# Attention with a maximum pass: the sum over the first 1024 keys moves from TensorE's products with ones to ScalarE, and the maximum product leads in each step

## The chip, the cores and the metric

The kernel runs on one core of a Trainium2 chip. The metric is the time of one launch on the device in microseconds (us); of several runs the median counts. A profile is one execution of the program, taken by the hardware profiler. The engines are TensorE (PE, its weight loads PEld), VectorE (DVE), ScalarE (ACT), GpSimd (POOL) and SyncE (SP, which here issues the transfers).

## The reference, cut to what matters

One transformer layer over 4096 tokens of width 512: attention with 16 query heads of 32 and one shared key/value head, then a routed feed-forward network. The change concerns the attention alone.

```python
q = q * cos + _rotate_half(q) * sin
k = k * cos + _rotate_half(k) * sin
scores = jnp.matmul(q, jnp.swapaxes(k, -1, -2)) * hd ** (-0.5)
attn = jax.nn.softmax(scores, axis=-1)
out = jnp.matmul(attn, v)
```

Everything is float32. For each head and each of the 4096 queries, the softmax runs over all 4096 keys.

## The kernel before

The program has four stages one after the other: projections, attention, routing with the shared network, experts. The attention stage is 128 *units*, one for each block of 512 queries (8 blocks) and head (16). The first and the last block are written out, the six between them are a hardware loop on every engine.

A unit does two things side by side.

The *maximum pass* is for a unit one or two ahead: for each of four query tiles of 128 queries and each of eight chunks of 512 keys, TensorE forms a product with queries on the partitions (`max_product`, line 648, tile ps_max, four banks). VectorE reduces each to 128 maxima (`reduce_chunk`, line 739). After the 32nd, `split_maxima` (lines 743 to 749) takes the maximum over the eight chunks in small reductions, negates it and splits it into two rounded parts, which SP moves into two extra rows of the query operand q_ext (`place_maxima`). A product may go into a bank when the one four before it has been reduced (max_done).

The *score pass* is for the unit itself: 32 key tiles of 128 keys, each a product with keys on the partitions (`score`, line 655, tile ps_s, a ring of three banks); the extra rows subtract the query's maximum in the same product. ScalarE takes the exponential (line 634) into one of 16 buffers *probs*, each of two key tiles. TensorE weighs the values with them in groups of four buffers (`weigh_group`, line 663): products with 32 columns, four of them side by side in the four column groups of the array.

The sums of the weights are formed in two places. GpSimd adds the first eleven buffers together, in ten additions of 128x1024 (line 586). In the next unit `add_weights` (line 676) sums the remaining ten key tiles and GpSimd's two halves over the partitions, by twelve products with a block of ones. ScalarE copies the unit's weighed values out of PSUM (`copy_acc`, line 603, before step 2's exponentials) and the sums as well (`copy_sums`, line 611). SP moves both so that four heads share 128 partitions (`move`, four transfers each). Once for four units VectorE merges the four column groups' parts (line 757), adds up and inverts the sums; SP spreads the inverses over partitions by way of DRAM (`spread_inverses`, five transfers with a wait between), and VectorE multiplies (line 769). In units 2 to 5 of a block TensorE also projects a tile of the block before (line 682).

The order on each engine is written out by hand. A unit has 16 steps j of two score products and two maximum products. The maximum pass runs LEAD = 7 steps and a unit ahead, so that step 1, 5, 9 and 13 of a unit form the first two products of a query tile; behind just these steps stands a weighing group, and behind that of step 5 the products with ones. ps_s's ring has an extra turn for the sums. A buffer of *probs* is written again only when GpSimd and TensorE have read it (pool_step, group_weighed).

## Time and profile before

| | |
|---|---|
| median of three runs | 4821.15 us (4818.14 to 4821.82) |
| profiled execution | 4813.21 us, span 4811.5 us |
| PE busy | 4537.0 us, 94% of the span |
| PEld busy | 2716.6 us, 56% |
| DVE busy | 3174.6 us, 66% |
| ACT busy | 2399.4 us, 50% |
| POOL busy | 3344.1 us, 70% |
| mean granted TensorE clock | 0.971 of full speed |

The span is the time from the first to the last instruction in the profile. The shares are means over four stages with different limits: the attention stage, from 325 to 3771 us, is the one that the change touches. Matmuls are pipelined: the duration of one runs on beyond the start of the next, so the interval between two starts is the cost of one in a stream. The same holds for the other engines' short instructions. A DVE instruction that waits for nothing starts before the end that the record gives for the one before.

### The profile page before, as it was taken

To read this page: it belongs to the slowest core of one execution; us is meant where nothing else is said; L and a number is where in the kernel's file an instruction comes from. 1 tells how busy PE (TensorE), PEld (TensorE's weight loads), DVE (VectorE), ACT (ScalarE), POOL (GpSimd) and SP (SyncE) were. 2 spreads that over 40 slices of the span, in tenths; PEclk is the share of its full clock that TensorE was granted. 3 is DMA by queue.
4 is the path that set the end of the run, shared out by engine and by line. 5 is a ranking of instruction groups with operands and counts; after the bars stand their busy time and mean duration, and the time that the engine had idled before them with its cause. 6 is when DMAs were issued, how large, how long until landed. Compare 5 with 4: busy or idle time off the path is not lost. (4 is left out here: it accounts for less than half of the span.)

```text
span 4811.5 us, 79875 instructions
## 1 busy us (share of the span) xinstructions
PE 4537.0 (94%) x23064; PEld 2716.6 (56%) x23064; DVE 3174.6 (66%) x5606; ACT 2399.4 (50%) x4818; POOL 3344.1 (70%) x1734
## 2 busy tenths in 40 slices
PE   6889999999999999999999999999999759998887
PEld 4546666666666566666666665666666224333655
DVE  4468887787788778878887887888788352221111
ACT  1326666666566666666665665666566420000111
POOL 1339998898899889888988998899889338200111
PEclk9979999999999999999999999999999889999988
DMA  4221110100010010001100100100010231111444
GB/s 154 87 72 43 39 45 24 38 22 24 21 37 23 20 37 23 22 21 37 25 20 19 41 23 20 37 23 23 21 37 19 77 112 46 35 35 60 144 144 116
DMA packets 206438, 224.74 MB, mean 47 GB/s; under 512 B 100221, under 2 KB 116605, under 8 KB 205504
## 3 DMA queue, kind: packets, MB, share of 16 engines
q1 hardware_dynamic: 189584, 195.10, 13.8%
q0 software_dynamic: 14848, 17.12, 1.6%
q10 hardware_dynamic: 1584, 7.47, 0.4%
q8 instruction: 194, 3.18, 0.3%
q14 instruction: 228, 1.87, 0.1%
HBM read 124.31 MB, written 86.07 MB: 44 GB/s over the span
## 5 line engine op out<-in xcount | busy, mean ns | idle before, releaser
L586 POOL TENSOR_TENSOR pool_sum<-pool_sum,probs 128x1024 f32<-128x1024 f32 x1152 | 2755.0, 2391 | 243.7 <-ACT probs L634 151.3
L739 DVE TENSOR_REDUCE chunk_max<-ps_max 128x1 f32<-128x512 f32 x4096 | 2509.4, 682 | 576.7 <-PE ps_max L648 575.7
L634 ACT ACTIVATE probs<-ps_s 128x512 f32<-128x512 f32 x4096 | 2066.6, 624 | 605.7 <-PE ps_s L655 605.5
L655 PE MATMUL ps_s<-q_ext,k_ext 98*128 98x512 f32 x4096 | 1707.4, 417 | 17.3 <-issue 15.9
L648 PE MATMUL ps_max<-k_ext,q_ext 96*128 96x512 f32 x4096 | 1649.3, 405 | 14.5 <-DVE chunk_max L739 9.7
L648 PEld LDWEIGHTS ps_max<-k_ext,q_ext 96*128 96x128 f32 x4096 | 1267.8, 310 | 168.6 <-DVE chunk_max L739 28.0
L655 PEld LDWEIGHTS ps_s<-q_ext,k_ext 98*128 98x128 f32 x4096 | 777.9, 190 | 473.1 <-issue 450.9
L663 PE MATMUL ps_acc<-probs,v_ext 128*32 128x512 f32 x8192 | 990.2, 601 | 1.0 <-ACT probs L634 1.0
L663 PEld LDWEIGHTS ps_acc<-probs,v_ext 128*32 128x32 f32 x8192 | 214.4, 109 | 441.0 <-issue 439.7
L586 POOL TENSOR_TENSOR pool_sum<-probs 128x1024 f32<-128x1024 f32 x128 | 304.0, 2375 | 178.8 <-ACT probs L634 178.6
L676 PE MATMUL ps_s<-probs,v_ext 128*32 128x512 f32 x2560 | 351.3, 592 | 0.0
L611 ACT ACTIVATE sum_copy<-ps_s 128x512 f32<-128x512 f32 x128 | 76.5, 597 | 496.9 <-PE ps_s L676 469.5
L1191 ACT ACTIVATE sig<-ps_g 128x512 f32<-128x512 f32 (+1 forms) x48 | 28.6, 596 | 432.8 <-PE ps_g L1207 432.8
L676 PEld LDWEIGHTS ps_s<-probs,v_ext 128*32 128x32 f32 x2560 | 96.4, 110 | 229.8 <-issue 229.5
L1334 POOL MEMSET nothing<- 128x2 int32 x1 | 0.1, 100 | 320.1 <-POOLq L1099 320.1
L1319 POOL TENSOR_TENSOR add_to<-slot_rows,nothing 128x2 int32<-128x2 int32 x16 | 3.0, 186 | 286.1 <-DVE e_out L1438 275.6
L1217 PE MATMUL ps_d<-sw_dn,mid 128*128 128x512 f32 (+1 forms) x384 | 184.6, 628 | 17.7 <-DVE mid L1241 17.7
L1207 PE MATMUL ps_g<-h_all,sw_in 128*128 x384 | 175.2, 599 | 18.1 <-PEq L853 18.1
L203 POOL TENSOR_TENSOR early<-by_cos,by_sin 128x256 f32<-128x256 f32 x64 | 46.9, 733 | 200.7 <-DVE by_sin L380 200.7
L292 PE MATMUL ps_qkv<-w_attn_sb,h_t 128*128 128x64 f32 (+1 forms) x512 | 152.7, 442 | 24.9 <-ACT h_t L223 24.9
L603 ACT ACTIVATE acc_copy<-ps_acc 128x512 f32<-128x512 f32 x128 | 76.5, 598 | 189.3 <-PE ps_acc L663 179.2
L757 DVE TENSOR_REDUCE weighed<-acc_parts 128x256 f32<-128x1024 f32 x64 | 126.9, 2024 | 41.3 <-DMA acc_parts<-acc_copy 41.3
(173 smaller groups left out, 2539.6 us busy)
## 6 DMA issues: line engine op xcount, KB each, us to landing
acc_parts<-acc_copy SPq DMA_DIRECT2D x512, 64.0 KB, 2.0
q_ext<-q_part SPq DMA_DIRECT2D x384, 64.0 KB, 1.8
q_part<-early SPq DMA_DIRECT2D x16, 1024.0 KB, 5.6
wg<-in_L_ffn_w_gate_dram SPq DMA_DIRECT2D x16, 704.0 KB, 5.2
wu<-in_L_ffn_w_up_dram SPq DMA_DIRECT2D x16, 704.0 KB, 9.7
x_row<-x SPq DMA_DIRECT2D x34, 256.0 KB, 2.7
xg<-blank SPq DMA_DIRECT2D x16, 529.0 KB, 3.1
slot_rows<-xg SPq DMA_DIRECT2D x16, 529.0 KB, 3.8
```

Of the source, the lines that this page charges most:

```text
L292: last = pe.matmul(ps_qkv[n][:, lo:hi], h_t[n][:, k, :], w_sb[:, k, lo:hi], start=(k == 0), stop=(k == KC - 1))
L586: pool.tensor_tensor(pool_sum[n][:, :], before[:, :], probs[i][:, :], ALU.add).then_inc(pool_step, 1)
L603: act.activation(acc_copy[n][:, :], ps_acc[:, :], ACT.Copy).then_inc(acc_copied, 1)
L634: act.activation(probs[j][:, m * BLK:(m + 1) * BLK], ps_s[:, place_of(kt, first), :], ACT.Exp, scale=SCALE).then_inc(exp_done, 1)
L648: pe.matmul(ps_max[:, i % 4, :], q_ext[n][0:QROWS, :].rearrange("r (p j) -> r p j", j=TPB)[:, :, j], k_ext[0:QROWS, part * BLK:(part + 1) ...
L655: pe.matmul(ps_s[:, place_of(kt, first), :], k_ext[:, kt * P:(kt + 1) * P], q_ext[v][:, :], start=True, stop=True).then_inc(s_done, 1)
L663: last = pe.matmul(ps_acc[HD * c:HD * (c + 1), :], v_ext[:, kt, 0:HD], probs[kt // 2][:, (kt % 2) * BLK:(kt % 2 + 1) * BLK], start=(g == 0 ...
L676: last = pe.matmul(ps_s[HD * c:HD * (c + 1), place, :], v_ext[:, 0, HD:2 * HD], moving, start=(i < 4), stop=(i >= len(halves) - 4))
L739: ve.tensor_reduce(chunk_max[n][:, i // CHUNKS, i % CHUNKS:i % CHUNKS + 1], ps_max[:, i % 4, :], AX.X, ALU.max).then_inc(max_done, 1)
L757: ve.tensor_reduce(weighed[:, at], acc_parts[:, :, at].rearrange("p c n -> p n c"), AX.X, ALU.add).then_inc(acc_merged, 1)
L1207: last = pe.matmul(bank[:, :], w_in[:, k, at:at + P], h_all[:, k, bass.ds(b * BLK, BLK)], start=(k == 0), stop=(k == KC - 1))
L1217: last = pe.matmul(ps_d[j % 2][:, :], mid[0:M, f, j * P:(j + 1) * P], w_dn[0:M, f, :], start=(f == 0), stop=(f == FT))
```

## The change

ScalarE sums the weights of the first two chunks (1024 keys) of each query tile straight from the maximum products, while they lie in ps_max's banks 0 and 1: an exponential with the maximum of these 1024 keys as bias, of which only the sum over the row is kept. VectorE reduces the two chunks in one instruction of 1024 elements; that maximum is the bias. The product that would overwrite the two banks (the fifth and the sixth of a tile) now waits for ScalarE's sum (`free_bank`). Later a factor, exp(first maximum - maximum), rescales the sum; SP moves sum and factor, and GpSimd multiplies them into a fifth part of the sums.

GpSimd still makes ten additions, over buffers 4 to 14 in place of 0 to 10. Buffer 15 and GpSimd's two halves are left for the products with ones, one round of four in place of three rounds; they move from step 5 to step 9.

In each step the order of TensorE's products becomes maximum, score, maximum, score.

With it: VectorE's merge goes in four pieces at four steps into double buffers, the multiplication by the inverses goes from VectorE to GpSimd's queue (after its fifth addition in each group's second unit), and SP's spreading of the inverses goes from the end of a group's first unit to its second, ahead of the maxima.

```diff
-SUM_VISIT = 5
+SUM_VISIT = 9
-POOL_PAIRS = 11
+COUNT_STEP = 5
+POOL_FIRST = 4
+POOL_LAST = 14
+POOL_STEPS = POOL_LAST - POOL_FIRST
+REDUCES = 28
+POOL_SCALES = 5
-MERGES = {(0, 5): (0, 1), (0, 9): (2,), (1, 5): (3,)}
+MERGES = {(0, 5): (0,), (0, 9): (1,), (0, 13): (2,), (1, 1): (4,), (1, 5): (3,)}
...
+            def move_first(u, v, n, g):
+                sp.wait_ge(factor_ready, u + 1)
+                for k, src in enumerate((first_sum[n], factor[n])):
+                    sp.dma_start(first_parts[g][v * HD:(v + 1) * HD, k, :], src[:, :]).then_inc(first_moved[n], 16)
...
-                    finish(u - 1, before, 1 - n, sum_event(u - 1) + 1)
+                    turn_before = (s - 1) // HPI % 2
+                    move_acc(u - 1, before, 1 - n, turn_before)
+                if v == 1 and not (isinstance(u, int) and u == 1):
+                    spread_inverses(b * TURNS + s // HPI)
                 if not (last and s == H - 1):
                     place_maxima(u + 1, (v + 1) % HPI, 1 - n)
-                if v == 0 and not (isinstance(u, int) and u == 0):
-                    spread_inverses(b * TURNS + s // HPI)
+                    move_first(u + 1, (v + 1) % HPI, 1 - n, (s + 1) // HPI % 2)
+                if not first:
+                    move_sums(before, 1 - n, turn_before, sum_event(u - 1) + 1)
...
+            def sum_first(u, n, t, moved):
+                act.wait_ge(max_done, u * REDUCES + t * (CHUNKS - 1) + 1)
+                act.activation(first_bias[t % 2][:, :], chunk_max[n][:, t, 0:1], ACT.Copy, scale=-SCALE).then_inc(bias_ready, 1)
+                if moved is not None:
+                    act.wait_ge(first_moved[n], 32 * moved)
+                act.wait_ge(bias_ready, u * TPB + t + 1)
+                act.activation(unused[:, :], ps_max[:, 0:2, :].rearrange("p a n -> p (a n)"), ACT.Exp, bias=first_bias[t % 2][:, :],
+                               scale=SCALE, accum_out=first_sum[n][:, t:t + 1]).then_inc(first_summed, 1)
+
+            def find_factor(u, n):
+                act.wait_ge(below_ready, u + 1)
+                act.activation(factor[n][:, :], below[n][:, :], ACT.Exp, scale=SCALE).then_inc(factor_ready, 1)
...
+                    if j == PAIRS - LEAD + 1 and not (last and s == H - 1):
+                        find_factor(u + 1, 1 - n)
...
+                    if j % GP == VISIT and not (last and s + ahead >= H):
...
+                        sum_first(u + ahead, m, jj // GP, moved)
...
+            def free_bank(u, i):
+                if 0 <= (i - 4) % CHUNKS < 2:
+                    pe.wait_ge(first_summed, u * TPB + (i - 4) // CHUNKS + 1)
+                else:
+                    pe.wait_ge(max_done, u * REDUCES + reduced(i - 4))
...
-                halves = [probs[kt // 2][:, (kt % 2) * BLK:(kt % 2 + 1) * BLK] for kt in range(2 * POOL_PAIRS, KT)]
+                halves = [probs[kt // 2][:, (kt % 2) * BLK:(kt % 2 + 1) * BLK] for kt in range(2 * POOL_LAST + 2, KT)]
...
-                    score(u, v, 2 * j, first)
...
                     for m in range(2):
-                        if m:
-                            score(u, v, 2 * j + 1, first)
                         if maxima:
...
-                            pe.wait_ge(max_done, (u + 1) * KT + 2 * (j + LEAD) + m - 3)
+                            free_bank(u + ahead, 2 * jj + m)
                             max_product((v + ahead) % HPI, 2 * jj + m)
+                        score(u, v, 2 * j + m, first)
...
+                if part < 2:
+                    ve.tensor_reduce(chunk_max[n][:, t, 0:1], ps_max[:, 0:2, :].rearrange("p a n -> p (a n)"), AX.X, ALU.max).then_inc(max_done, 1)
```

## Rows read from the trace of the kernel before

**Rows 1.** Windows: stretch, length, busy time (instructions) by engine, granted clock, DMA share, GB/s.

```profile
2002.00:2028.00 26.00, 26.00 (x156) 16.31 (x152) 20.16 (x37) 17.08 (x34) 23.87 (x11) 1.00 0.08 20
...
2040.00:2044.00 4.00, 4.00 (x12) 2.42 (x16) 2.52 (x4) 2.39 (x4) 0.20 (x1) 0.50 0.03 8
```

**Rows 2.** Timeline of VectorE, last instruction of three units' maxima: start, duration, idle before.

```profile
2332.60 0.16 DVE L749 TENSOR_REDUCE max_parts<-neg_pair 128x4 f32<-128x8 f32 x1
...
2358.51 0.16 DVE L749 TENSOR_REDUCE max_parts<-neg_pair 128x4 f32<-128x8 f32 x1
...
2384.64 0.16 DVE L749 TENSOR_REDUCE max_parts<-neg_pair 128x4 f32<-128x8 f32 x1
```

**Rows 3.** Timeline of TensorE's products, one burst of a unit.

```profile
2002.67 0.50 PE L655 MATMUL ps_s<-q_ext,k_ext 98*128 98x512 f32 x1
2003.01 0.40 PE L648 MATMUL ps_max<-k_ext,q_ext 96*128 96x512 f32 x1
...
2006.32 0.40 PE L648 MATMUL ps_max<-k_ext,q_ext 96*128 96x512 f32 x1
...
2008.51 0.50 PE L655 MATMUL ps_s<-q_ext,k_ext 98*128 98x512 f32 x1
```

**Rows 4.** Timeline of TensorE's weight loads, from the products with ones on.

```profile
2020.07 0.13 PEld L676 LDWEIGHTS ps_s<-probs,v_ext 128*32 128x32 f32 x4 [0.30 <-issue]
...
2021.79 0.12 PEld L676 LDWEIGHTS ps_s<-probs,v_ext 128*32 128x32 f32 x2 [0.30 <-issue]
...
2022.76 0.19 PEld L655 LDWEIGHTS ps_s<-q_ext,k_ext 98*128 98x128 f32 x1 [0.84 <-issue]
2022.87 0.31 PEld L648 LDWEIGHTS ps_max<-k_ext,q_ext 96*128 96x128 f32 x1
```

**Rows 5.** Groups of ScalarE's instructions by line and shape: busy us, mean ns | idle.

```profile
L634 ACT ACTIVATE probs<-ps_s 128x512 f32<-128x512 f32 x4096 | 2066.6, 624 | 605.7 <-PE ps_s L655 605.5
...
L223 ACT ACTIVATE h_t<-ps_t,mod_cols 128x128 f32<-128x128 f32 x128 | 47.9, 463 | 26.3 <-PE ps_t L275 26.3
...
L1362 ACT ACTIVATE esig<-ps_gu 128x256 f32<-128x256 f32 x32 | 12.3, 384 | 171.6 <-PE ps_gu L1390 171.6
...
L638 ACT ACTIVATE exp_warm<-blank 128x1 f32<-128x1 f32 x1 | 0.2, 203 | 0.0
```

**Rows 6.** Timeline of ScalarE in one unit.

```profile
2003.21 4.03 ACT L634 ACTIVATE probs<-ps_s 128x512 f32<-128x512 f32 x8 [1.71 <-PE ps_s L655]
...
2014.56 0.60 ACT L603 ACTIVATE acc_copy<-ps_acc 128x512 f32<-128x512 f32 x1 [1.49 <-PE ps_acc L663]
2015.05 4.02 ACT L634 ACTIVATE probs<-ps_s 128x512 f32<-128x512 f32 x8
```

**Rows 7.** Timeline of VectorE, one unit, and the merge of another.

```profile
2001.34 0.19 DVE L746 TENSOR_REDUCE max_parts<-chunk_max 128x4 fp32r<-128x32 f32 x1
...
2001.84 1.29 DVE L739 TENSOR_REDUCE chunk_max<-ps_max 128x1 f32<-128x512 f32 x2
2003.45 4.88 DVE L739 TENSOR_REDUCE chunk_max<-ps_max 128x1 f32<-128x512 f32 x8 [0.32 <-PE ps_max L648]
2009.29 4.88 DVE L739 TENSOR_REDUCE chunk_max<-ps_max 128x1 f32<-128x512 f32 x8 [0.96 <-PE ps_max L648]
...
2051.54 3.98 DVE L757 TENSOR_REDUCE weighed<-acc_parts 128x256 f32<-128x1024 f32 x2
```

**Rows 8.** Timeline of SP's issues, the accumulators' move.

```profile
2015.18 2.48 SPq L526 DMA_DIRECT2D acc_parts<-acc_copy  x4
```

**Rows 9.** DMA issues: count, KB each, median us from issue to landing.

```profile
acc_parts<-acc_copy SPq DMA_DIRECT2D x512, 64.0 KB, 2.0
```

**Rows 10.** Timeline of GpSimd, additions without a pause.

```profile
1997.69 14.72 POOL L586 TENSOR_TENSOR pool_sum<-pool_sum,probs 128x1024 f32<-128x1024 f32 x6
```

**Rows 11.** Groups of GpSimd's instructions by line and shape.

```profile
L203 POOL TENSOR_TENSOR early<-by_cos,by_sin 128x256 f32<-128x256 f32 x64 | 46.9, 733 | 200.7 <-DVE by_sin L380 200.7
```

**Rows 12.** Timeline of TensorE, where the loop over blocks turns.

```profile
2039.74 0.79 PE L655 MATMUL ps_s<-q_ext,k_ext 98*128 98x512 f32 x1 [3.20 <-issue]
```

More of the change, by code:

```diff
@@ L465, in attention_phase @@
         inv_stored, inv_spread = sem("inv_stored"), sem("inv_spread")
+        bias_ready, first_summed, below_ready, factor_ready = (sem(n) for n in ("bias_ready", "first_summed", "below_ready", "factor_ready"))
+        first_moved, first_scaled = [sem(f"first_moved{n}") for n in range(2)], sem("first_scaled")
         o_done, x2_ready, vstep = sem("o_done"), sem("x2_ready"), sem("vstep2")
@@ L621, in unit @@
                 halves[1 - n] = b * (H // 2) + (s - 1 - (1 - n)) // 2
-                group = b * TURNS + s // HPI if s % HPI == 1 and not (isinstance(b, int) and b == 0 and s == 1) else None
+                group = b * TURNS + s // HPI if s % HPI == 1 and not (isinstance(b, int) and b == 0 and s <= 1 + HPI) else None
                 for j in range(PAIRS):
@@ L635, in unit @@
                                        ACT.Exp, scale=SCALE).then_inc(exp_done, 1)
+                    ahead, jj = (1, j + LEAD) if j < PAIRS - LEAD else (2, j + LEAD - PAIRS)
+                    if j % GP == VISIT and not (last and s + ahead >= H):
+                        w, m = s + ahead, (n + ahead) % 2
+                        moved = None
+                        if jj == 0 and not (isinstance(b, int) and b == 0 and w < 2):
+                            moved = b * (H // 2) + (w - m) // 2
+                        sum_first(u + ahead, m, jj // GP, moved)
             act.wait_ge(blank_zero, 1)
             act.activation(exp_warm[:, :], blank[:, 0, 0:1], ACT.Exp)
+            for t in range(TPB):
+                sum_first(0, 0, t, None)
+            find_factor(0, 0)
+            for t in range(LEAD // GP + 1):
+                sum_first(1, 1, t, None)
             by_blocks(act, unit)
@@ L746, in split_maxima @@
                 ve.tensor_reduce(max_parts[n][:, 0, :], chunk_max[n][:, :, :], AX.X, ALU.max, negate=True)
[L747 to L754 removed]
+                ve.tensor_reduce(neg_parts[:, :, 0], chunk_max[n][:, :, :], AX.X, ALU.max, negate=True)
@@ new lines, in split_maxima, with merge_acc @@
+                ve.tensor_reduce(neg_parts[:, :, 2], chunk_max[n][:, :, 0:1], AX.X, ALU.max)
+                chain.step(ve.tensor_reduce(neg_parts[:, :, 1].bitcast(F32R), chunk_max[n][:, :, :], AX.X, ALU.max))
+                ve.tensor_reduce(max_parts[n][:, 1, :].bitcast(F32), neg_parts[:, :, 0:2], AX.X, ALU.add).then_inc(parts_ready, 1)
+                ve.tensor_reduce(below[n][:, :], neg_parts[:, :, 0::2], AX.X, ALU.add).then_inc(below_ready, 1)
+            def merge_acc(group, g, i):
+                at = slice(i * P, (i + 1) * P)
+                if i == 0:
@@ L755, in merge_acc @@
                     for n in range(2):
                         ve.wait_ge(acc_moved[n], 128 * (group + 1))
-                ve.tensor_reduce(weighed[:, at], acc_parts[:, :, at].rearrange("p c n -> p n c"), AX.X, ALU.add).then_inc(acc_merged, 1)
-            def invert(group):
+                    if not (isinstance(group, int) and group == 0):
+                        ve.wait_ge(att_ready, group)
+                ve.tensor_reduce(weighed[:, at], acc_parts[g][:, :, at].rearrange("p c n -> p n c"), AX.X, ALU.add).then_inc(acc_merged, 1)
@@ L761, in invert @@
+            def invert(group, g):
                 for n in range(2):
                     ve.wait_ge(sum_moved[n], 128 * (group + 1))
[L763 removed]
+                ve.wait_ge(first_scaled, group + 1)
+                ve.tensor_reduce(sums[:, :], sum_parts[g][:, :, :].rearrange("p c n -> p n c"), AX.X, ALU.add).then_inc(sum_merged, 1)
                 ve.wait_ge(sum_merged, group + 1)
@@ L834, in _ @@
             group = NB * TURNS - 1
-            merge_acc(group, 0)
-            merge_acc(group, 1)
-            invert(group)
-            ve.wait_ge(acc_merged, 2 * (group + 1))
+            for i in range(TPB):
+                merge_acc(group, (TURNS - 1) % 2, i)
+            invert(group, (TURNS - 1) % 2)
+            ve.wait_ge(acc_merged, TPB * (group + 1))
             ve.wait_ge(inv_spread, 16 * HPI * (group + 1))
```

109 lines of the change are left out of this document (66 added, 43 removed).

## The prediction

> **What bounds the kernel now.** I read the table of windows first, to see which engine has no idle time in the attention stage. In a stretch of one unit TensorE is busy for all 26.00 us at full granted clock, the others are not [rows 1]. Then the timeline of VectorE: the closing instruction of the maxima comes once a unit, so its starts are a ruler. Units repeat every 25.91 us, and one whose step 5 holds both halves of the merge takes 26.13 [rows 2]. Averaged with one merge unit in four a unit is 25.95 us, and there are 128.
>
> Then TensorE's timeline. Four pairs of steps and one weighing group make a *burst*: score at 2002.67, the next product 0.34 later, then one every 0.236 us ((2006.32 - 2003.01)/14), then the weighing group, next burst at 2008.51, so 5.84 us [rows 3]. Four bursts are 23.36; the ones-products add the remaining 2.55. Nothing in this chain waits: TensorE's own instruction stream is the bound, so an instruction taken out of it is time, until another engine cannot follow.
>
> **Change, part 1: fewer ones-products (TensorE).** Twelve per unit become four. They issue in sets of four weight loads, two sets to a round of four products; from 2020.07 to 2021.79 four sets pass, 1.72 us [rows 4]. Two of three rounds go, four sets: **-1.72 us a unit**. TensorE alone would then need 25.91 - 1.72 = 24.19.
>
> **Part 2: the maximum product leads.** In mid-burst the order of two alternating products costs nothing: the interval is the same in both directions [rows 3]. After a weighing group, though, the first weight load is not covered. The score's load takes 0.19 us, the maximum product's 0.31, with as many columns (its stationary operand is strided, line 648) [rows 4]. At least nothing is lost (if the part not covered is the same), at most 0.12 us, four times a unit: 0 to 0.48. I take the middle, **+0.24 us**, since the next product is 0.34 after the score instead of 0.236, so only part of the 0.19 shows.
>
> The Trainium skill, "TensorE: Matmul & The Clock Gate", section "LDWEIGHTS (loading the stationary operand)", says that a weight load's time goes by the number of its columns. Here it does not: 0.31 against 0.19 with 128 columns each [rows 4]. By that rule the +0.24 would be 0 and the forecast some 31 us lower.
>
> **Part 3: ACT's new work and the return of the banks.** Per query tile ACT gets a 128x1 copy (0.20, the row of the warm-up), a wait for its own copy, and an exponential over 1024 elements with a bias operand and an accumulated sum. No row shows the last. From 256 elements (0.384) to 512 (0.624) is 0.24 per 256, so 1024 need 1.10; the row with two operand columns (0.463 for 128 elements, where the line gives 0.264) makes one operand 0.10 [rows 5]. So 1.2 at most by these rows, 1.10 at least; I take 1.15, and 1.05 until the next can start (exponentials follow every 0.50 although each takes 0.62 [rows 5, 6]). Reading out the sum lies between 0 and one more small instruction, 0.20; I take 0.1.
>
> Products 4 and 5 of a tile now wait for that sum (free_bank), with the scores queued behind them. A plain burst, zero at its leading product: the reductions of chunks 2 to 7 start 0.44 after their product and follow every 0.61, so the joint reduction starts at 4.10. It has twice the elements; a little under two intervals, 1.2, is its upper bound and what I take (at least one interval, 0.6) [rows 7]. It ends at 5.3. ACT has finished its eight exponentials (4.03 us, from 0.8: the first starts 0.54 after the burst's first score [rows 3, 6]) at 4.9, so: copy from 5.4, exponential from 5.6, sum out at 6.8 to 6.95. Product 4 wants to go at 5.84 + 1.05 = 6.9. Late by 0 to 0.1: **+0.05** a unit, as half the bursts have a longer slack.
>
> Two bursts of four don't have it, because ACT copies a result of 0.5 us in them:
> - After step 1 the sum holds ACT until 6.75, 0.9 into the next burst. Then comes the accumulator copy, 0.5 [rows 6], and only at 1.4 the first exponential, which was at 0.8. The scores' ring has three banks: score 3, wanted at 1.75, needs exponential 0 done (1.4 + 0.62 + 0.06 = 2.1). From there TensorE runs at ACT's 0.50 instead of two products' 0.47. Score 7 goes at 4.1, wanted 3.65: 0.45 late.
> - At step 8 VectorE's six small reductions stand before the joint one (four are 0.50 now [rows 7], so 0.7), at step 9 one round of ones follows (+0.86). The sum ends about 0.75 into the next burst, find_factor 0.15 and copy_sums 0.5 follow, the exponentials again start at 1.4: 0.45 late.
>
> ACT gains about 0.05 in either where the lead of part 2 lengthens the burst before, so **+0.85 us** a unit. The bounds: 0.4 if the sum's readout is free and the exponential takes 1.05, 1.1 at the other ends.
>
> **Parts hidden.** VectorE saves four starts of reductions and adds two small ones; its merge in four pieces of 1.0 us (two halves are 3.98 now [rows 7]) stands where it has 0.96 idle, after the joint reduction. The first piece may wait for the accumulators' DMAs: the copy is 0.6 later than now, four issues are 2.48, landing 2.0 [rows 8, 9], against a step that reaches the merge at about the same time as now. That gives back what the old merge cost (26.13 - 25.91 in one unit of four [rows 2]), so 0 is taken for both; between -0.05 and +0.15 a unit. POOL: the same ten additions, every 2.45 us (14.72/6), 24.53 a unit [rows 10]. It takes over the scaling (128x512: between the 0.73 of 256 elements and the 2.45 of 1024 [rows 10, 11], about 1.3) and a tiny product (under 0.3) once in four units: 24.95, still under the new 25.3. Its last addition ends some 9 us into the next unit, the ones-products at step 9 come at 15. SP: the five issues of the inverses, with their wait of 2 us, now stand ahead of the maxima's two, at 8 to 13.5 us into a unit; the maxima are there at 14.5 and used at 25. The two new issues and the sums' four end near 21. Nothing waits for SP. The lead-in: each of its six tiles waits for ACT once, +2 us in all; the tail loses two rounds like any unit.
>
> **Sum.** -1.72 + 0.24 + 0.05 + 0.85 = -0.58 us a unit; 128 units: -74; lead-in +2: -72. The profiled execution took 4813.2, so 4741; the median of the runs stands 8 above it: **4749 us**.
>
> **Rivals.**
> 1. *ACT keeps up and POOL becomes the floor.* If the stalls of the two copy bursts mostly vanish (a shorter sum, exponentials that start earlier), TensorE's 24.2 to 24.4 lies under POOL's 24.95. Then a unit loses 25.95 - 24.95 = 1.0: -128 + 2, 4695. For it: every term of part 3 is a few tenths, and ACT is free 8.8 us a unit (32 exponentials of 0.50 and two copies are 17.1). Against it: the copies stand directly behind the sum in ACT's queue. Where POOL catches up in the units with an output projection, it goes to 4650.
> 2. *Slower: the summing exponential is dearer than its rows.* Place: ACT's queue, four times a unit. Each extra e delays both copy bursts by e and the other two by about half, 3e a unit. From e = 0.2 the gain of 0.58 is gone; at e = 0.3 a unit is 25.95 + 0.32 and the time 4749 + 128 x 0.9 = 4864. For it: no accumulated sum is in the trace, and it may be an instruction with a wait of its own, each at least 0.20 here. Against it: I have already put 0.1 there, and no ACT row of 128x1 costs more than that 0.20.
> 3. *The change does what it says and moves nothing.* Full cost of the lead (0.48) and stalls of 1.2, as when each stalled product also shows its 0.31 load: 4821. For it: loads wait with their products, so each stall can uncover one. Against it: it needs nearly all upper ends together.
>
> A fall of TensorE's clock is not among them: after 3.20 us without work it is seen at its half level [rows 12, 1], but no stall above lasts over half a microsecond.
>
> **Numbers.** Forecast 0.54, rival 1 0.23, rival 2 0.14, rival 3 0.09. A measurement of this kernel can tell about 0.2%, 10 us, from no change. Faster 0.77 (forecast and rival 1), same 0.09 (rival 3), slower 0.14. The forecast's own range, stalls 0.4 to 1.1 and lead 0 to 0.48, is 4690 to 4800. The range for 8 in 10 reaches down to rival 1 with POOL catching up, 4650, and up over rival 3 to 4825; the most of rival 2 and the best of rival 1 are left out.
>
> **What would show it.** The ones-products: a third of the matmul records. The ruler of VectorE's closing instruction at 25.2 to 25.5 us. TensorE idle, or at a 0.50 pace, in the bursts from steps 2 and 10, ended by ACT's probabilities; little idle before products 4 and 5. The first product after a weighing group: next one 0.34 to 0.46 later. The summing exponential 1.1 to 1.2 us, with or without a second record. It is wrong if the products wait for first_summed in every burst (rival 2), or if POOL has no idle time left and TensorE waits for pool_sum (rival 1).

## The result, and the profile after

The changed kernel takes **4756.2 us** (median; 4749.8 to 4760.5), the kernel before 4821.5 beside it: a ratio of 0.9864, 95% interval 0.9848 to 0.9880. The forecast was 4749 us. The profiled execution took 4760.5 us, its span is 4758.7.

First the window of one unit, to set against the 2002 window of [rows 1]: stretch, length, busy time (instructions) of PE, PEld, DVE, ACT, POOL, granted clock, DMA share, GB/s.

```profile
2317.00:2343.00 26.00, 26.00 (x141) 16.38 (x140) 21.78 (x38) 23.34 (x50) 24.83 (x12) 1.00 0.10 21
```

TensorE is still busy throughout, but with 141 products where there were 156. ScalarE went from 17.1 to 23.3 us, GpSimd from 23.9 to 24.8. A second bound has moved close, and the sum of busy time does not say which of them sets the end. The ruler of [rows 2], VectorE's closing instruction, now line 841:

```profile
2294.29 0.16 DVE L841 TENSOR_REDUCE max_parts<-neg_parts 128x4 f32<-128x8 f32 x1
...
2319.50 0.16 DVE L841 TENSOR_REDUCE max_parts<-neg_parts 128x4 f32<-128x8 f32 x1
...
2344.71 0.16 DVE L841 TENSOR_REDUCE max_parts<-neg_parts 128x4 f32<-128x8 f32 x1
```

A unit takes 25.21 us, before 25.91. Now two bursts of one unit in TensorE's timeline, to set against [rows 3]: a plain one from 2327.68, and the one with the accumulator copy from 2333.63. Shown are the leading maximum product, then scores 0, 3 and 7 of each.

```profile
2327.68 0.62 PE L729 MATMUL ps_max<-k_ext,q_ext 96*128 96x512 f32 x1
2328.14 0.40 PE L744 MATMUL ps_s<-q_ext,k_ext 98*128 98x512 f32 x1
...
2329.56 0.40 PE L744 MATMUL ps_s<-q_ext,k_ext 98*128 98x512 f32 x1
...
2331.44 0.40 PE L744 MATMUL ps_s<-q_ext,k_ext 98*128 98x512 f32 x1
...
2333.63 0.63 PE L729 MATMUL ps_max<-k_ext,q_ext 96*128 96x512 f32 x1
2334.09 0.40 PE L744 MATMUL ps_s<-q_ext,k_ext 98*128 98x512 f32 x1
...
2335.65 0.50 PE L744 MATMUL ps_s<-q_ext,k_ext 98*128 98x512 f32 x1
...
2337.69 0.40 PE L744 MATMUL ps_s<-q_ext,k_ext 98*128 98x512 f32 x1
...
2339.87 0.62 PE L729 MATMUL ps_max<-k_ext,q_ext 96*128 96x512 f32 x1
```

After a weighing group the next product follows 0.46 us later, before 0.34 [rows 3]. The plain burst takes 5.95 (before 5.84). In the copy burst score 3 goes at 2.02, in the plain one at 1.88; score 7 at 4.06 against 3.76; the burst takes 6.24, 0.29 more. The burst with the sums' copy takes 6.21, from 2321.47 in the same timeline. ScalarE beside the second burst, to set against [rows 6], and the two new groups, to set against [rows 5]:

```profile
2333.18 0.20 ACT L674 ACTIVATE first_bias<-chunk_max 128x1 f32<-128x1 f32 x1 [0.58 <-DVE chunk_max L828]
2333.42 1.11 ACT L678 ACTIVATE unused<-ps_max,first_bias 128x1024 f32<-128x1024 f32 x1
2334.43 0.19 ACT L678 ACTIVATION_READ_ACCUMULATOR unused<-ps_max,first_bias 128x1 f32 x1
2334.52 0.59 ACT L654 ACTIVATE acc_copy<-ps_acc 128x512 f32<-128x512 f32 x1
2335.00 4.01 ACT L703 ACTIVATE probs<-ps_s 128x512 f32<-128x512 f32 x8
2339.15 0.20 ACT L674 ACTIVATE first_bias<-chunk_max 128x1 f32<-128x1 f32 x1
```

```profile
L678 ACT ACTIVATE unused<-ps_max,first_bias 128x1024 f32<-128x1024 f32 x512 | 570.4, 1114 | 19.2 <-ACT first_bias L674 1.0
L678 ACT ACTIVATION_READ_ACCUMULATOR unused<-ps_max,first_bias 128x1 f32 x512 | 98.5, 192 | 0.0
```

The sum begins when VectorE's joint reduction ends. The accumulator copy then stands between the sum and the eight exponentials, and the first of these starts 1.37 us into the burst (2335.00 - 2333.63).

**The account.** From the first ruler mark to the last lie 127 intervals: 3413.6 us before, 3335.0 after, -78.7. The first of them is 3.7 us longer (25.7, before 22.1), as the last two of the lead-in's six tiles lie in it; the other 126 give -82.3, 0.65 each. The lead-in is longer: the first mark stands at 325.7 instead of 318.4, and as the first maximum product also started 2.1 us later, the lead-in up to this mark is +5.1. From the last mark to the gate product of the next stage it was 73.4 us and is 81.7: +8.3. The sum is -65.3, and so is the difference of the medians. The two profiles differ by less (52.7), as stages that the change does not touch were some 12 us longer in the second one.

### The profile page after: what moved, and what is told of

The parts are those of the page before. It is cut to its first block and busy times, and to the rows that moved or that the text cites. A ratio compares the mean times of both kernels' runs of the same rounds, so it can differ in the third digit from the quotient of the medians.

```text
span 4758.7 us, 77123 instructions
## 1 busy us (share of the span) xinstructions
PE 4464.6 (94%) x21016; PEld 2643.2 (56%) x21016; DVE 3126.3 (66%) x5383; ACT 3099.6 (65%) x6482; POOL 3378.5 (71%) x1797
## 5 line engine op out<-in xcount | busy, mean ns | idle before, releaser
L830 DVE TENSOR_REDUCE chunk_max<-ps_max 128x1 f32<-128x512 f32 x3072 | 1888.1, 682 | 528.8 <-PE ps_max L729 528.4
L729 PE MATMUL ps_max<-k_ext,q_ext 96*128 96x512 f32 x4096 | 1787.8, 438 | 44.1 <-ACT unused L678 22.7
L744 PE MATMUL ps_s<-q_ext,k_ext 98*128 98x512 f32 x4096 | 1679.5, 411 | 1.2 <-ACT probs L703 1.0
L744 PEld LDWEIGHTS ps_s<-q_ext,k_ext 98*128 98x128 f32 x4096 | 789.3, 193 | 144.4 <-ACT probs L703 34.5
L828 DVE TENSOR_REDUCE chunk_max<-ps_max 128x1 f32<-128x1024 f32 x512 | 623.0, 1217 | 5.0 <-PE ps_max L729 3.9
L678 ACT ACTIVATE unused<-ps_max,first_bias 128x1024 f32<-128x1024 f32 x512 | 570.4, 1114 | 19.2 <-ACT first_bias L674 1.0
L674 ACT ACTIVATE first_bias<-chunk_max 128x1 f32<-128x1 f32 x512 | 104.0, 203 | 325.8 <-DVE chunk_max L828 303.8
L852 DVE TENSOR_REDUCE weighed<-acc_parts 128x128 f32<-128x512 f32 x128 | 137.2, 1074 | 47.6 <-issue 44.0
L1454 ACT ACTIVATE esig<-ps_gu 128x256 f32<-128x256 f32 (+1 forms) x48 | 18.3, 382 | 224.5 <-PE ps_gu L1482 224.5
```

Source lines behind the costliest of these rows:

```text
L678: act.activation(unused[:, :], ps_max[:, 0:2, :].rearrange("p a n -> p (a n)"), ACT.Exp, bias=first_bias[t % 2][:, :], scale=SCALE, accum_ ...
L729: pe.matmul(ps_max[:, i % 4, :], q_ext[n][0:QROWS, :].rearrange("r (p j) -> r p j", j=TPB)[:, :, j], k_ext[0:QROWS, part * BLK:(part + 1) ...
L744: pe.matmul(ps_s[:, place_of(kt, first), :], k_ext[:, kt * P:(kt + 1) * P], q_ext[v][:, :], start=True, stop=True).then_inc(s_done, 1)
L828: ve.tensor_reduce(chunk_max[n][:, t, 0:1], ps_max[:, 0:2, :].rearrange("p a n -> p (a n)"), AX.X, ALU.max).then_inc(max_done, 1)
L830: ve.tensor_reduce(chunk_max[n][:, t, part - 1:part], ps_max[:, i % 4, :], AX.X, ALU.max).then_inc(max_done, 1)
L852: ve.tensor_reduce(weighed[:, at], acc_parts[g][:, :, at].rearrange("p c n -> p n c"), AX.X, ALU.add).then_inc(acc_merged, 1)
```

## The experiments

The theory after the first look: TensorE's stream sets a unit, plus the lateness of ScalarE in the two copy bursts; the lead of the maximum product costs more than forecast and buys more than forecast. Every run's common unit is the ruler's, as above. The kernel before took 4823.5, 4828.4 and 4831.5 us beside the three sets of four runs, so differences of a few us are better read from the ruler and the trace.

| kernel | us | ratio to before, 95% | common unit |
|---|---|---|---|
| changed | 4756.2 | 0.9864 (0.9848 to 0.9880) | 25.22 |
| lead alone (on before) | 4871.8 | 1.0101 (1.0084 to 1.0118) | 26.31 |
| score leads | 4845.7 | 1.0045 (1.0029 to 1.0062) | 25.94 |
| longer sum | 4826.7 | 1.0008 (0.9999 to 1.0018) | 25.77 |
| half sum | 4681.4 | 0.9699 (0.9683 to 0.9715) | 24.63 |
| half sum, score leads | 4730.8 | 0.9793 (0.9773 to 0.9813) | 25.09 |
| two rounds | 4827.8 | 0.9997 (0.9986 to 1.0007) | 25.80 |
| contiguous | 4735.9 | 0.9807 (0.9791 to 0.9823) | 24.98 |
| late copy | 4828.6 | 1.0004 (0.9994 to 1.0014) | 25.01, many 27 to 28 |
| late copy in part | 4747.4 | 0.9826 (0.9806 to 0.9847) | 25.02 |
| short tail | 4750.5 | 0.9839 (0.9823 to 0.9856) | 25.22 |
| best a (three edits) | 4716.2 | 0.9767 (0.9748 to 0.9786) | 24.6 to 25.0 |
| best b (four edits) | 4708.2 | 0.9752 (0.9733 to 0.9771) | 24.6 to 25.0 |

### What the lead costs: on the kernel before, alone

```diff
-                    score(u, v, 2 * j, first)
                     for m in range(2):
-                        if m:
-                            score(u, v, 2 * j + 1, first)
                         if maxima:
                             max_product((v + ahead) % HPI, 2 * jj + m)
+                        score(u, v, 2 * j + m, first)
```

> The kernel before with one part of the change alone: in each pair of a step the maximum product is issued ahead of the score product. Theory (from the trace of after, where a weighing group followed by a maximum product takes 0.46 us against 0.34 for one followed by a score product): the load of the maximum product's stationary operand is never covered behind a weighing group, so the full difference of the two loads, 0.12 us, is paid in each of 4 groups a unit: 0.48 us times 128 units = +61 us, 4882 us. The prediction's own term was half of that, +31 us, 4852. Rival: the load is covered and the order costs nothing, 4821.

Measured: 4871.8 us, the unit 26.31 against 25.91, **+0.40 us**. The first two products of a burst and the start of the next, in TensorE's timeline of this run:

```profile
2316.72 0.63 PE L648 MATMUL ps_max<-k_ext,q_ext 96*128 96x512 f32 x1
2317.18 0.41 PE L655 MATMUL ps_s<-q_ext,k_ext 98*128 98x512 f32 x1
...
2322.67 0.63 PE L648 MATMUL ps_max<-k_ext,q_ext 96*128 96x512 f32 x1
```

No summing exists here, and the interval after the weighing group is 0.46 as in the changed kernel. So the cost belongs to the load. It is nearly the upper bound of the prediction's 0 to 0.48, not its middle.

### What the lead buys: the score leads again

```diff
                     for m in range(2):
+                        score(u, v, 2 * j + m, first)
                         if maxima:
...
                             max_product((v + ahead) % HPI, 2 * jj + m)
-                        score(u, v, 2 * j + m, first)
```

> The changed kernel with this part undone: the score product leads again in each pair. Rival, the lead is pure cost: 0.48 us less a unit, some 60 us, so 4695 us. Theory, the lead also buys: with the score first, each maximum product ends one score product (about 0.24 us) later, the first maximum's reduction and the sum behind it with it, so the copy bursts get their stall back (the prediction had 0.85 a unit there, after shows 0.55) and perhaps the plain bursts as well: between 0.48 - 0.30 = 0.18 us a unit gained (4733 us) and, if all four bursts stall by 0.24, 0.5 us a unit lost (4820 us). I expect 4735 to 4780.

Measured: 4845.7 us, the unit 25.94: 0.72 us longer than with the maximum first, and the whole gain of the change is gone. The rival fell, and my range was too low too. A plain burst and the one with the accumulator copy, first score and score 3 of each:

```profile
2330.88 0.50 PE L744 MATMUL ps_s<-q_ext,k_ext 98*128 98x512 f32 x1
...
2332.40 0.49 PE L744 MATMUL ps_s<-q_ext,k_ext 98*128 98x512 f32 x1
...
2336.85 0.50 PE L744 MATMUL ps_s<-q_ext,k_ext 98*128 98x512 f32 x1
...
2338.97 0.50 PE L744 MATMUL ps_s<-q_ext,k_ext 98*128 98x512 f32 x1 [0.36 <-ACT probs L703]
...
2343.43 0.50 PE L744 MATMUL ps_s<-q_ext,k_ext 98*128 98x512 f32 x1
```

With the score first, score 3 wants to go 1.52 us into a burst instead of 1.88, and it goes at 2.12. The copy burst takes 6.58, the one with the sums' copy 6.65 (2324.23 to 2330.88), where an undisturbed burst of this order takes 5.83 (the run with half the sum, below): stalls of 0.75 and 0.82 against 0.29 and 0.26. The plain burst shown takes 5.97, so with this order the plain bursts stall too, 0.14 each.

### Is it ScalarE's lateness: a longer and a shorter sum

```diff
-                act.activation(first_bias[t % 2][:, :], chunk_max[n][:, t, 0:1], ACT.Copy, scale=-SCALE).then_inc(bias_ready, 1)
+                act.activation(first_raw[t % 2][:, :], chunk_max[n][:, t, 0:1], ACT.Copy).then_inc(raw_ready, 1)
+                act.wait_ge(raw_ready, u * TPB + t + 1)
+                act.activation(first_bias[t % 2][:, :], first_raw[t % 2][:, :], ACT.Copy, scale=-SCALE).then_inc(bias_ready, 1)
```

> The changed kernel with one more dependent copy of 128x1 on ScalarE ahead of each bias, some 0.24 us more in every summing of a tile; the result is unchanged. Prediction's rival 2: the time of a unit grows by 3 times what is added, +0.72 us, +92 us: 4848. Theory after the trace: only the two bursts with a copy on ScalarE are late, the plain ones have some slack left: 2 times, +0.48 us a unit, +61 us: 4817. Rival: the stall is not ScalarE's at all (the matmuls are late for their own loads): 0, 4756.

Measured: 4826.7 us, the unit +0.55 us. The added copy is 0.20 long and moves the sum by e = 0.24, so the price is 2.3e. The bursts of one unit took 6.44 (accumulator copy, +0.20), 6.62 (sums' copy, +0.41; 6.49 in the next unit), 6.00 and 6.84 (plain, +0.05 and +0.03). The two terms of the prediction's "3e" for the copy bursts hold roughly, and the third, for the plain bursts, was nearly nothing: their slack holds. One weight load in each kind of copy burst shows who is waited for:

```profile
2327.09 0.19 PEld L748 LDWEIGHTS ps_s<-q_ext,k_ext 98*128 98x128 f32 x1 [0.20 <-ACT probs L707]
...
2340.07 0.19 PEld L748 LDWEIGHTS ps_s<-q_ext,k_ext 98*128 98x128 f32 x1 [0.27 <-ACT sum_copy L664]
```

In the burst with the sums' copy it is score 2 that waits, for the bank that the copy empties; the prediction had score 3 and the exponential there too.

```diff
-                act.activation(unused[:, :], ps_max[:, 0:2, :].rearrange("p a n -> p (a n)"), ACT.Exp,
+                act.activation(unused[:, 0:BLK], ps_max[:, 0, :], ACT.Exp,
...
-                pool.tensor_tensor(sum_parts[g][:, 4, :], first_parts[g][:, 0, :], first_parts[g][:, 1, :], ALU.mult).then_inc(first_scaled, 1)
+                pool.tensor_tensor(sum_parts[g][:, 4, :], first_parts[g][:, 0, :], first_parts[g][:, 1, :], ALU.add).then_inc(first_scaled, 1)
```

> The changed kernel with the summing exponential over 512 elements (the first chunk alone) in place of 1024, and an addition in place of the product of the factor: it leaves out the weights of the second chunk and the rescaling. Each summing is then shorter by about half of 1.1 us. Theory: ScalarE's lateness is the whole of the 0.55 us that the copy bursts lose, so a unit takes 25.22 - 0.55 = 24.67 us and the time 4756 - 70 = 4686 us, unless GpSimd's additions hold a unit at about 24.95 us: 4721. Rival, the stalls come from the banks that VectorE holds or from the loads: nothing, 4756.

Measured: 4681.4 us, the unit 24.63. That is what remains when the stalls go: 25.91 - 1.72 + 0.40 = 24.59. GpSimd's floor does not show in these units. Its timeline in this run:

```profile
2349.09 22.09 POOL L634 TENSOR_TENSOR pool_sum<-pool_sum,probs 128x1024 f32<-128x1024 f32 x9
2371.14 2.39 POOL L634 TENSOR_TENSOR pool_sum<-probs 128x1024 f32<-128x1024 f32 x1
```

The ten additions of a unit follow without a pause, 24.5 us, and the scaling comes on top in one unit of four. So GpSimd is at its limit here, and the 24.95 of rival 1 does not hold TensorE's units back in the blocks in which four units with an output projection take 28 us. The first block has no such units, and there the floor shows: its last six intervals are 25.1 to 26.2 us, and TensorE's products with ones wait for GpSimd:

```profile
596.98 0.62 PE L765 MATMUL ps_s<-probs,v_ext 128*32 128x512 f32 x2 [1.32 <-POOL pool_sum L634]
```

So GpSimd catches up in the units with a projection, as the rival's lower end had it, and where there are none it sets the unit.

### Do cost and purchase come apart: half the sum, the score leading

The two edits above together.

> The kernel with the summing exponential over 512 elements, with the score product leading again; as there, the weights of the second chunk and the rescaling are left out. It asks whether the order's two effects come apart. Theory: the order costs 0.40 us a unit at the loads, and what it buys back (1.2 us a unit in the full kernel) is only ScalarE's lateness. With the sum halved ScalarE has some 0.4 us to spare in each burst, so the score's lead costs at most 0.24 us in each of the two copy bursts and nothing in the others, and saves 0.40: 24.2 to 24.75 a unit, 4630 to 4697 us, likeliest 4665. Rival one, GpSimd's floor of the prediction (24.95 a unit with all its work): then no faster than 4720. Rival two, the maximum product's lead gains something besides ScalarE's lateness: as in the full kernel 90 us slower, 4770.

Measured: 4730.8 us, the unit 25.09, 0.46 longer than with the maximum first. It is outside my range. Rival one's number (no faster than 4720) would fit, but the kernel with the same work on GpSimd and the other order has units of 24.63. The bursts say why: first score of a plain burst, first score of the copy burst, its score 3.

```profile
2334.03 0.50 PE L744 MATMUL ps_s<-q_ext,k_ext 98*128 98x512 f32 x1
...
2339.86 0.50 PE L744 MATMUL ps_s<-q_ext,k_ext 98*128 98x512 f32 x1
...
2341.70 0.51 PE L744 MATMUL ps_s<-q_ext,k_ext 98*128 98x512 f32 x1
```

The plain burst takes 5.83 (5.95 with the maximum first) and keeps the saving at the load. In the copy burst score 3 goes at 1.84. There the exponentials start 1.19 us after the burst (2341.05 in ScalarE's timeline); with the maximum first it was 0.96 (2339.34 - 2338.38). That is the one product, 0.23, that I had counted. But score 3 also *wants* to go 0.35 earlier, 1.53 instead of 1.88, as it no longer has one more product and the slow load ahead of it. I had left that out. Together that is 0.58 us in each of two bursts, of which 0.48 and 0.43 show here (6.31 and 6.26 in TensorE's timeline, against 5.83). In the full kernel the copy bursts lose 0.46 and 0.56 more than with the maximum first, and the plain ones 0.14 each; the ruler has 0.72, and 4 x 0.12 saved at the loads, 1.20.

### Is TensorE's stream still the bound: one more round of ones

```diff
                 halves += [pool_sum[n][:, m * BLK:(m + 1) * BLK] for m in range(2)]
+                halves = halves + halves
```

> The changed kernel with the one round of ones-products issued twice, so a second round of 8 products a unit; the sums come out doubled (the output is not the reference's). The prediction priced a round at 0.86 us a unit on TensorE's path (two rounds removed: 1.72). Theory: +0.86 us a unit, of which ScalarE's lateness in the following burst may absorb up to 0.3: +70 to +110 us, 4826 to 4866. Rival: TensorE does not set the unit any more (ScalarE or GpSimd does), and a round more costs next to nothing: 4756 to 4780.

Measured: 4827.8 us, the unit 25.80: +0.58. The bursts, by their leading product: the plain one with two rounds, then the one with the sums' copy.

```profile
2330.48 0.62 PE L729 MATMUL ps_max<-k_ext,q_ext 96*128 96x512 f32 x1
...
2338.13 0.63 PE L729 MATMUL ps_max<-k_ext,q_ext 96*128 96x512 f32 x1
...
2344.06 0.62 PE L729 MATMUL ps_max<-k_ext,q_ext 96*128 96x512 f32 x1
```

7.65 is 5.93 + 1.72, so a round costs the 0.86 of the prediction; and the burst behind it takes 5.93, its stall of 0.26 is gone, because ScalarE had the time. 0.86 - 0.26 = 0.60.

### Why the lead's load is slow: a contiguous operand

```diff
-                pe.matmul(ps_max[:, i % 4, :], q_ext[n][0:QROWS, :].rearrange("r (p j) -> r p j", j=TPB)[:, :, j],
+                pe.matmul(ps_max[:, i % 4, :], q_ext[n][0:QROWS, j * P:(j + 1) * P],
...
-                    sp.dma_start(q_ext[v][QROWS + part:QROWS + part + 1, :].bitcast(F32),
-                                 max_parts[n][:, part, :].bitcast(F32)).then_inc(max_placed[v], 16)
+                    for j in range(TPB):
+                        sp.dma_start(q_ext[v][QROWS + part:QROWS + part + 1, j * P:(j + 1) * P].bitcast(F32),
+                                     max_parts[n][:, part, j:j + 1].bitcast(F32)).then_inc(max_placed[v], 16)
```

The move of sums and factors is cut into four in the same way.

> The changed kernel with the maximum product's stationary operand read from 128 neighbouring elements of a row instead of every fourth: the queries of a tile are the neighbouring ones, and the small transfers of maxima, sums and factors go in four pieces each (12 more issues a unit on SyncE's queue). The result is unchanged. Theory: the load is slow because its columns lie 16 bytes apart; contiguous it takes 0.19 us as the score product's does, the maximum product behind a weighing group starts 0.34 us after it instead of 0.46, and 0.4 us a unit is gained where the leading product is paid for (24.8 against 25.2). Part is given back, since each burst is then shorter and ScalarE as late as before: in the two copy bursts 0.1 each, so 0.2 us a unit remains: 4756 - 26 = 4730 us. Rival: the load's 0.31 us has nothing to do with the stride (96 rows, another operand): no change, 4756, or slower by the added transfers.

Measured: 4735.9 us, the unit 24.98, -0.24. The group of loads in the changed kernel (its page), then in this one:

```profile
L729 PEld LDWEIGHTS ps_max<-k_ext,q_ext 96*128 96x128 f32 x4096 | 1269.8, 310 | 625.0 <-DVE chunk_max L828 418.3
```

```profile
L731 PEld LDWEIGHTS ps_max<-k_ext,q_ext 96*128 96x128 f32 x4096 | 781.7, 191 | 695.7 <-DVE chunk_max L830 418.3 <-ACT unused L680 100.9 <-DVE chunk_max L832 34.0
```

310 ns against 191 with the same 96 rows and 128 columns: it was the stride. A plain burst takes 5.80 (5.95), but the copy bursts 6.24 and 6.29, stalls of 0.44 and 0.49 instead of 0.26 and 0.29: four times 0.15 are gained and 0.38 is given back. The rule weighed in the prediction, "TensorE: Matmul & The Clock Gate", section "LDWEIGHTS (loading the stationary operand)" in the Trainium skill, that the columns set the time, so holds here for neighbouring columns only. With these, the loads of 96 rows (this row) and of 98 rows (the scores') take 191 and 190 ns in this run. The Trainium skill, "SBUF — State Buffer" (the note on cachelines in "Door 1"), says that accesses which each cross to a new line of 16 bytes pay; every fourth fp32 is such a pattern, and the two rows above agree with that.

### The copy bursts: the accumulator copy later

```diff
-                    if j == VISIT + 1 and not first:
+                    if j == VISIT + 1 and not first and s in O_UNITS:
                         copy_acc(u - 1, 1 - n, group)
...
+                        if kt == 9 and not first and s not in O_UNITS:
+                            copy_acc(u - 1, 1 - n, group)
```

> The changed kernel with ScalarE's copy of the weighed sums moved out of the burst's start to the middle of its last pairs (ahead of key tile 9's exponential), in all units but those with an output block. Theory: at the burst's start the copy adds its 0.48 us to the summing exponential in front of the scores, and that costs the 0.29 us by which that burst is long; later it falls into the time that ScalarE idles ahead of the next joint maximum (0.58 us): 0.29 us a unit in three units of four, 28 us: 4728. Rival: the copy is work that ScalarE must do anyway between two summings, and its lateness only moves to the next burst: 4756.

Measured: 4828.6 us, 72 slower than the changed kernel. Most units did take 25.01, as expected; but the first of a group of four heads took 27.2 to 28.5 and the second mostly 25.9 to 27.8. VectorE in one of them:

```profile
2270.19 1.21 DVE L830 TENSOR_REDUCE chunk_max<-ps_max 128x1 f32<-128x1024 f32 x1
2273.89 1.06 DVE L854 TENSOR_REDUCE weighed<-acc_parts 128x128 f32<-128x512 f32 x1 [2.48 <-issue]
2274.86 3.67 DVE L832 TENSOR_REDUCE chunk_max<-ps_max 128x1 f32<-128x512 f32 x6
```

The first piece of the merge stands in step 5. The copy now starts at 2269.3 (ScalarE's timeline) and takes 0.6; four issues of 2.48 and 2.0 to land [rows 8, 9] make 2274.4, about where the merge starts. Until then VectorE stands for 2.5 us with the chunk reductions queued behind it, and TensorE's next maximum products want the banks. TensorE's products there, and a window behind the wait (columns as in the first one above):

```profile
2273.86 0.40 PE L746 MATMUL ps_s<-q_ext,k_ext 98*128 98x512 f32 x1
2275.60 0.67 PE L731 MATMUL ps_max<-k_ext,q_ext 96*128 96x512 f32 x1 [1.34 <-DVE chunk_max L832]
2276.07 0.63 PE L746 MATMUL ps_s<-q_ext,k_ext 98*128 98x512 f32 x1
2276.49 0.63 PE L731 MATMUL ps_max<-k_ext,q_ext 96*128 96x512 f32 x1
```

```profile
2276.10:2282.70 6.60, 6.60 (x28) 2.85 (x30) 5.21 (x13) 3.89 (x8) 6.36 (x4) 0.50 0.03 3
```

TensorE stands for 1.34 us, and then its granted clock is 0.50, the 1.2 GHz level: a product follows every 0.43 us, not every 0.24, and the weighing group takes 3.64 us, not 1.92. This burst, with its round of ones, takes 11.72 us (2271.97 to 2283.69) where the changed kernel's takes 6.81. Of the 4.9 us more the wait is 1.5 (1.74 between two starts in place of 0.24), and about 3.4 is the lower clock.

I had named nothing for the copy's readers. The test of that reason leaves those units out (`s in O_UNITS or s % HPI == 0` in both conditions):

> The changed kernel with the late copy of the weighed sums, but not in the units that begin a group of four heads, where VectorE's merge in step 5 reads the copied pieces. In the run with all of them late those units and the ones behind them took 27.2 to 28.3 us, the others 25.0 against 25.2. Theory: the loss there was the merge's wait for the transfers (2.5 us on VectorE, which holds up the chunk reductions); without it the gain stands alone: 9 of 16 units 0.2 us shorter, 8 blocks, -15 us: 4741. Rival: the later copy is itself too late for something else in each group: slower than 4756.

Measured: 4747.4 us; units with the late copy 25.0, a group's first two 25.1 to 25.4; the units of 27 and 28 us are gone but for those of the projection. The sum of the 127 intervals is 9.1 us below the changed kernel's. So the loss came from the merge's wait, and in the burst read above two thirds of it was the fall of the clock that followed. The gain is 0.2 us a unit, two thirds of the copy burst's 0.29.

### The tail

```diff
+TAIL_STEPS = 6
...
+                steps = TAIL_STEPS if last and s == H - 1 else POOL_STEPS
...
-                for i in range(1, POOL_STEPS + 1):
+                for i in range(1, steps + 1):
```

The ones-products of the last unit begin at the pairs that GpSimd no longer adds.

> The changed kernel with the very last unit's GpSimd additions cut from 10 to 6, the ones-products taking the other four pairs directly. The result is unchanged. Theory: after the last unit TensorE waits 7.1 us for GpSimd's last additions; four additions of 2.38 us fewer end that wait, 8 products more cost about 2 us: -5 us, 4751. Rival: something else (the sums' transfers and the inversion) is late there as well, and the tail does not shorten: 4756.

Measured: 4750.5 us. TensorE's first product with ones on the last partial sums, in the changed kernel and in this one:

```profile
3707.38 1.07 PE L765 MATMUL ps_s<-probs,v_ext 128*32 128x512 f32 x2 [7.09 <-POOL pool_sum L634]
```

```profile
3698.17 3.84 PE L767 MATMUL ps_s<-probs,v_ext 128*32 128x512 f32 x18 [2.10 <-POOL pool_sum L636]
```

The wait falls from 7.1 to 2.1 us, and last mark to gate product from 81.7 to 74.3. The ratios' intervals overlap with the changed kernel's; it is the trace that shows the gain.

### Together

> Three edits together: the contiguous stationary operand, the late copy outside the group's first units, the short tail. Result unchanged. Sum of the single effects: 4736 - 6 (tail) - 15 to -30 (the copy's burst is 0.49 us long in the contiguous kernel, 0.29 in the changed one) = 4700 to 4715. If GpSimd's floor of 24.9 us a unit holds, where the contiguous kernel stands already at 24.98, only the tail's part is left: 4730.

Measured: 4716.2 us, just above what the single effects add up to. The tail gives less than in the run before: last mark to gate product is 79.7 us here (77.5 in the next run), not 74.3, as the last weighing group comes 39.8 us (36.9) after the last mark in place of 32.8. The granted clock up to there is 0.83 (0.91) in place of 1.00.

Some 50 of the common units take 24.6 to 24.7, some 20 take 25.0 to 25.1, in this run and in the next. 14 or 15 of the 20 are the first units of a group of four heads, which keep the early accumulator copy. The copy burst of such a unit (2203.63 to 2209.94, copy at 2204.58) and of the unit behind it, with the copy late (2231.97), in the next run's TensorE timeline:

```profile
2203.63 0.50 PE L735 MATMUL ps_max<-k_ext,q_ext 96*128 96x512 f32 x1
...
2209.94 0.50 PE L735 MATMUL ps_max<-k_ext,q_ext 96*128 96x512 f32 x1
...
2228.65 0.50 PE L735 MATMUL ps_max<-k_ext,q_ext 96*128 96x512 f32 x1
...
2234.59 0.50 PE L735 MATMUL ps_max<-k_ext,q_ext 96*128 96x512 f32 x1
```

6.31 against 5.94, so the early copy's burst is 0.37 longer, and that is the difference between the two kinds of units. The next run moves a fourth thing:

```diff
-            ve.wait_ge(wo_loaded, 16)
-            for k in range(KC):
-                ve.tensor_tensor(wo_sb[:, k, :], wo_sb[:, k, :], kept.ga[:, :], ALU.mult).then_inc(wo_ready, 1)
             for i in range(KT + 2 * LEAD):
...
+            ve.wait_ge(wo_loaded, 16)
+            for k in range(KC):
+                ve.tensor_tensor(wo_sb[:, k, :], wo_sb[:, k, :], kept.ga[:, :], ALU.mult).then_inc(wo_ready, 1)
```

> The same three edits, and VectorE's scaling of the output projection's weights placed behind the first reductions instead of ahead of them (it waits 11 us there for the weights' load). Result unchanged. Theory: the first tiles' reductions and sums start up to 10 us sooner: 8 us below the run with three edits. Rival: other loads (keys, queries) are late there too, or the scaling is then in the way of the first unit: no change.

Measured: **4708.2 us**, 8.0 below the run with three edits, at a ratio of 0.9752 to the kernel before beside it. VectorE's first reductions in the changed kernel, and in this one:

```profile
298.61 2.50 DVE L909 TENSOR_TENSOR wo_sb<-wo_sb,ga 128x512 f32<-128x512 f32 x4 [11.45 <-DMA wo_sb<-in_L_attn_w_out_dram]
301.14 1.22 DVE L828 TENSOR_REDUCE chunk_max<-ps_max 128x1 f32<-128x1024 f32 x1
...
307.15 1.21 DVE L828 TENSOR_REDUCE chunk_max<-ps_max 128x1 f32<-128x1024 f32 x1
```

```profile
292.18 1.23 DVE L834 TENSOR_REDUCE chunk_max<-ps_max 128x1 f32<-128x1024 f32 x1 [4.38 <-PE ps_max L735]
```

## Why the prediction came out as it did

The time was met within 0.2%, and by the mechanism named: TensorE's stream less two rounds of ones, plus the lead, plus ScalarE's lateness in two bursts. That it came so near is partly luck. Two terms were mis-sized in opposite directions and nearly cancel. The units gave -82.3 in 126 intervals (forecast -74 in 128), and the ends of the stage took 17 of it back where 2 was forecast.

- **Part 1, the ones-products: right.** -1.72 us. A round put back costs 0.86 (7.65 - 5.93 = 2 x 0.86).
- **Part 2, the lead: mis-sized.** +0.24, the middle of 0 to 0.48, was taken; it was +0.40 alone on the kernel before, and 4 x 0.12 in the changed one (5.95 against 5.83). The argument for the middle, that only part of the score's 0.19 load shows, does not carry over: what shows more is nearly all of the 0.12 by which the strided load is longer (0.46 - 0.34).
- **Part 3, the copy bursts: mis-sized.** 0.85 forecast, 0.55 in the trace. (Two times 0.45, less 0.05 in either, is 0.80; the prediction's sum took 0.85.) ScalarE's side was met: exponentials from 1.37 (forecast 1.4), score 3 at 2.02 (2.1), score 7 at 4.06 (4.1). What failed is the other side, when TensorE *wants* to go: score 3 at 1.88, not 1.75, score 7 at 3.76, not 3.65. The lead that is paid for is also time for ScalarE; the prediction gave it 0.05 for this. So the two misses are one: the lead was made too small, as a cost and as a gift. With the measured terms: -1.72 + 0.48 + 0.55 = -0.69, against -0.58; 25.91 - 0.69 is 25.22, and the ruler says 25.21. In the burst with the sums' copy the place was another: score 2 waits there for the bank, not score 3 for an exponential.
- **Plain bursts: nearly nothing**, as forecast (0.05); with a sum 0.24 longer they lose 0.03 to 0.05.
- **The rows built by interpolation: met.** Summing exponential 1.114 us (1.10 to 1.20); readout a second record of 0.192, which holds ScalarE 0.1 longer (2334.52 - 2333.42 = 1.10 until the next starts; 1.15 taken); joint reduction 1.217 (1.2); merge piece 1.07 (1.0).
- **The lead-in: wrong step.** "+2 us in all" has no working behind it; +5.1 came up to the first mark and +3.7 in the interval behind it. There nothing else runs, and a tile's chain of joint reduction, bias and sum holds the next products: joint reductions follow every 6.0 us, 4.8 for a tile before.
- **The tail: wrong sign.** "Loses two rounds like any unit", but it became 8.3 us longer. The additions of the last unit cover pairs 4 to 14 now and end later, and no next unit hides them: TensorE waits 7.1 us for them.
- **Rivals.** Rival 1 needed stalls to vanish; half the sum makes them vanish, and the unit then goes to 24.6, under its 24.95, as long as GpSimd can catch up elsewhere; in the first block, where it can't, its floor shows (25.1 to 26.2). Rival 2's price was 2.3e, not 3e, and e was about -0.05. Rival 3's upper ends: one of its two (the lead) did come true. The forecast's own range, 4690 to 4800, is narrower than what the ends of its terms (stalls 0.4 to 1.1, lead 0 to 0.48) add up to, about 4660 to 4810; the measured time lies in both.

What stays open: the second unit of the last group of a block takes 25.0 to 26.4 us in the best kernel (best b). VectorE's addition of the sums' parts stands ahead of the chunk reductions there and waits 1.1 to 2.4 us; in the two units over 26 us TensorE then waits 0.8 and 0.9. In the changed kernel this addition doesn't wait. No run shows why its operands come later here and unevenly from block to block.

## What to carry to other kernels

Where two engines hand work back and forth, an instruction's price on the one is slack on the other: put both in one time line, when the one can and when the other wants, before adding terms. An order change is weighed at both ends too: here the same swap costs 0.40 us a unit where nothing waits and saves 0.72 where ScalarE is late. Before a consumer is delayed (the late copy, the last additions), name its own readers, and look at the first and last iteration, where no neighbour hides what the middle hides.

## What the runs showed of the hardware that was not expected

A weight load of 128 columns that lie 16 bytes apart takes 310 ns, of neighbouring ones 191 ns. In mid-stream this is hidden; behind a group of 16 products with loads of 32 columns 0.10 to 0.12 us of the difference shows each time. An exponential with an accumulated sum is two records, 1114 ns for 1024 elements and 192 ns for the readout, of which about 0.1 us is extra time on ScalarE. In the run with the late copy TensorE's granted clock fell to its 1.2 GHz level after TensorE, busy until then, had stood for 1.34 us; the fall cost more (about 3.4 us) than the wait (1.5).
